# Two fused adapter layers: the first operand of layer 2 in halves, its bias from the tables, and the second adapter slot ahead of two waits

## The chip, the cores and the metric

The kernel runs on one core of a Trainium2 chip. The metric is the time of one execution on the device in microseconds (us); lower is better. The engines are TensorE (PE), VectorE (DVE), ScalarE (ACT), GpSimd (POOL) and SyncE (SP), which issues all DMAs of this kernel.

## What is computed

The input x is 128 x 64 x 1024 in float32. Layer 1 multiplies each batch's 64 channels by a 64 x 64 matrix that the batch's index selects, and adds to x a base product with 8 rank-16 experts of which each row uses its top two. Layer 2 adds to that result a product of two parts: a base product with an adapter that the batch selects (32 of rank 16), and an FFN product whose operands are rounded to fp8.

```python
def _L0_cond_ref(x, weights, condition):
    return jnp.einsum('bct,bcd->bdt', x, weights[condition])
def _L0_ffn_ref(x, W_base, b_base, W_router, A, B):
    ...
    combine = ...   # softmax over 8 experts, top 2, renormalised
    h = jnp.einsum('nd,erd->ner', x_flat, A)
    expert_out = jnp.einsum('ner,eor->no', h * combine[:, :, None], B) * SCALING
    return x_flat @ W_base.T + b_base + expert_out
def _L1_cond_ref(x, adapter_ids, base_weight, base_bias, lora_A_w, lora_B_w):
    result = jnp.einsum('bsd,od->bso', x, base_weight) + base_bias
    h = jnp.einsum('bsd,brd->bsr', x, lora_A_w[adapter_ids])
    return result + jnp.einsum('bsr,bor->bso', h, lora_B_w[adapter_ids])
def _L1_ffn_ref(inp, weight, bias, input_scale, weight_scale):
    x_q, w_q = _quant_fp8(x, 1.0 / input_scale), _quant_fp8(weight, 1.0 / weight_scale)
    return (x_q @ w_q) * (input_scale * weight_scale) + bias

x = x + _L0_ffn_ref(_L0_cond_ref(x, L0_cond_weights, itok_B_0_15), ...)
x = x + _L1_ffn_ref(_L1_cond_ref(x, itok_B_6_15, ...), ...)
```

## The kernel before

The 8192 rows are cut into 64 tiles of 128 rows. Layer 1 runs over all tiles, then layer 2 does. The order on every engine is written out by hand: each engine has its own instruction stream and waits on semaphores, and the first and last tiles of each layer are unrolled around a loop of two tiles.

A product in nearly full precision takes three matmuls per block of 128 input columns: operand and weights are split into a high part in a reduced fp32 format and the remainder. st_h and st_l hold the two parts of the transposed operand, 128 x 1024, in two halves of 512 columns (half 0 feeds blocks k = 0 to 3, half 1 blocks 4 to 7). ACT writes st_h, DVE subtracts to get st_l; hi_done and lo_done count them by half.

Layer 1, one tile on PE: three column groups of 24 matmuls each into bank_g (lines 946 to 948), the next tile's selected 64 x 64 product into bank_t (L929), then nine matmuls that add the experts' output (L973 to L975). DVE evicts the three groups with the residual into x1buf (L812), between them st_l of the next tile (L717), then transposes the result in blocks (L821). SP stores x1buf (L410) and the blocks (L420). POOL adds the base bias (L548) and, in tiles 0 to 13, splits 16 table pieces (8 of the A adapters, 8 of the B adapters) and 24 pieces of layer 2's weights, three pieces a tile. SP stores the table pieces' halves in DRAM.

Layer 2, one tile t on PE: the wait for lo_done[0] and the adapter slot (slot_done), three groups of 24 matmuls (L998 to L1000) each behind the eviction of the tile before (val_done), the wait for b_stack and the adapter's inner product ht, three adapter matmuls (L1043), and 16 FFN matmuls of tile t - 1 (L1008) behind rqt_in. Each main group's h1_ps or main_done is signalled on its last matmul. ACT, for one tile: a share of moving ht (L616), the high halves of the next tile's operand (L669, turned_hi), the three evictions into val (L690). DVE: the fp8 rounding of the tile before (L839 to L857), the adapter's inner product, the output of two tiles before (L873), the low halves of the next operand (L863, turned_lo). POOL: the adapter slot of the next tile (L583, fill_slot) and obuf = x1buf + bias2 (L602). SP: adapter loads (L444, L451), the transposing DMA of rq (L495), the output store (L489), then, behind x1b_done of POOL's L602, the loads for tile t + 2 (L432, L436).

At the seam the last tile of layer 1 has no successor in layer 1. main_done is signalled on the last matmul of its third group (L964); ACT waits for it (L667) and then copies both halves. DVE finishes the evictions and the block transpose, then runs turned_lo(0, 0) (L901). PE's first group of layer 2 waits for lo_done[0] and x1_done[0].

The bias of layer 2's base product is added by two further rows of b_stack, against a row of ones in ht. Before, SP loads it into one partition (L471), ACT takes its high part (L676), DVE the rest (L907), and SP writes two rows into each of two b_stack buffers (L483) behind the wait of L480. PE waits for bias_rows ahead of the first adapter matmul (L1059).

POOL waits for x1_done[2] of the last tile and for bias2 (L590, L592) before its first tile of layer 2, which begins with fill_slot for tile 1.

## Time and profile before

| | us |
|---|---|
| median of 3 runs | 2044.39 (2043.88 to 2045.46) |
| the profiled execution | 2044.62 |
| its span | 2042.8 |
| PE busy | 2017.2 (99%) |
| DVE busy | 1410.8 (69%) |
| POOL busy | 518.9 (25%) |
| ACT busy | 394.0 (19%) |

The span is the part of the profiled execution that the records cover. Busy time of an engine counts its instructions' durations merged; PE's matmuls are pipelined, so that one is issued before the one ahead of it has drained, and a matmul's own duration is about twice its distance to the next. In timelines the first column is the start in us from the span's start.

### The profile page before, as it was taken

The page shows a single profiled execution, that of the slowest core. Times are in us where ns is not written, and L with a number is a line of the kernel's source. Part 1 is how long each engine was busy: PE and PEld are TensorE (multiplying, and loading weights), DVE is VectorE, ACT ScalarE, POOL GpSimd, SP SyncE. Part 2 cuts the span into 40 slices and gives each one's busy share as a digit, 9 for nine tenths or more (in the row PEclk, how much of TensorE's full clock was granted, in tenths as well). Part 3 has the DMA queues.
Part 4 walks back from the last instruction along what each step waited for, and adds up shares of the span by engine and source line. Part 5 has one row for each costly group of instructions (what it writes and reads, how often), then busy time and mean ns, then how long its engine had stood idle before and what let it go on. Part 6 is the DMA issues. An engine that isn't in the chain of part 4 may idle for free.

```text
span 2042.8 us, 36073 instructions
## 1 busy us (share of the span) xinstructions
PE 2017.2 (99%) x12032; PEld 1890.9 (93%) x12032; DVE 1410.8 (69%) x3754; ACT 394.0 (19%) x1084; POOL 518.9 (25%) x470
## 2 busy tenths in 40 slices
PE   6999999999999999999999999999999999999998
PEld 6999999999999999999988888888888888888887
DVE  6787766666655555555557777777777777777777
ACT  3121111111111111111121122112112112211211
POOL 3665311111111111111122223223223222222322
PEclk8999999999999999999999999999999999999999
DMA  7854433344333333333355655665666666566564
GB/s 238 246 172 148 132 108 102 103 122 115 100 95 103 107 104 94 94 109 105 103 165 162 158 159 153 170 162 150 172 159 157 164 164 160 153 172 162 147 173 113
DMA packets 220201, 289.92 MB, mean 142 GB/s; under 512 B 97795, under 2 KB 169477, under 8 KB 220166
## 3 DMA queue, kind: packets, MB, share of 16 engines
q1 hardware_dynamic: 220166, 289.56, 51.2%
q14 instruction: 26, 0.21, 0.0%
q8 instruction: 9, 0.15, 0.0%
HBM read 163.62 MB, written 109.05 MB: 133 GB/s over the span
## 4 chain that ended last, share of the span: by engine, by line
PE 97%; DVE 2%; SPq 1%; DMA 0%; issue 0%; ACT 0%; DVEq 0%; ACTq 0%
PE bank_g L946 13%; PE bank_g L948 13%; PE bank_g L947 13%; PE bank_g L1000 12%; PE bank_g L999 12%; PE bank_g L998 12%; PE bank_f L1008 10%; PE bank_t L929 5%; PE bank_g L973 1%; PE bank_g L974 1%; PE bank_g L975 1%; PE bank_g L1043 1%; SPq L359 0%; DVE st_l L863 0%; DMA wq<-b 0%
## 5 line engine op out<-in xcount | busy, mean ns | idle before, releaser
L946 PE MATMUL bank_g<-w0h,st_h 128*128 128x384 f32 (+1 forms) x1536 | 522.3, 340 | 3.0 <-DVE w0l L727 2.9
L948 PE MATMUL bank_g<-w0h,st_l 128*128 128x384 f32 (+1 forms) x1536 | 521.3, 339 | 0.0
L947 PE MATMUL bank_g<-w0l,st_h 128*128 128x384 f32 (+1 forms) x1536 | 521.0, 339 | 0.0
L998 PE MATMUL bank_g<-w1h,st_h 128*128 128x352 f32 x1536 | 505.7, 329 | 3.8 <-DVE st_l L863 3.8
L1000 PE MATMUL bank_g<-w1h,st_l 128*128 128x352 f32 x1536 | 496.5, 323 | 0.0
L999 PE MATMUL bank_g<-w1l,st_h 128*128 128x352 f32 x1536 | 495.7, 323 | 0.0
L863 DVE TENSOR_TENSOR st_l<-xbuf,st_h 128x512 fp32r<-128x512 f32 x128 | 212.5, 1701 | 189.3 <-ACT st_h L669 189.3
L548 POOL TENSOR_TENSOR xbuf<-xbuf,b_base_sb 128x1024 f32<-128x1024 f32 x64 | 153.9, 2405 | 697.3 <-PE bank_t L929 683.9
L998 PEld LDWEIGHTS bank_g<-w1h,st_h 128*128 128x128 f32 x1536 | 289.1, 188 | 12.5 <-DVE st_l L863 4.4
L946 PEld LDWEIGHTS bank_g<-w0h,st_h 128*128 128x128 f32 x1536 | 289.7, 189 | 3.9 <-DVE w0l L727 3.9
L999 PEld LDWEIGHTS bank_g<-w1l,st_h 128*128 128x128 f32 x1536 | 289.1, 188 | 1.5
L948 PEld LDWEIGHTS bank_g<-w0h,st_l 128*128 128x128 f32 x1536 | 289.7, 189 | 0.0
L947 PEld LDWEIGHTS bank_g<-w0l,st_h 128*128 128x128 f32 x1536 | 289.6, 189 | 0.0
L1000 PEld LDWEIGHTS bank_g<-w1h,st_l 128*128 128x128 f32 x1536 | 289.4, 188 | 0.0
L717 DVE TENSOR_TENSOR st_l<-bank_t,st_h 128x512 fp32r<-128x512 f32 x128 | 87.8, 686 | 249.5 <-ACT st_h L622 249.3
L1008 PE MATMUL bank_f<-wq,rqt 128*128 128x512 bf16 x1008 | 228.6, 380 | 0.0
L602 POOL TENSOR_TENSOR obuf<-x1buf,bias_sb 128x1024 f32<-128x1024 f32 x64 | 177.0, 2765 | 145.6 <-DMA out<-obuf 145.6
L583 POOL TENSOR_TENSOR w1h<-raw,ones 128x128 fp32r<-128x128 f32 x128 | 48.5, 401 | 588.6 <-DMA raw<-a_split 563.9
L1008 PEld LDWEIGHTS bank_f<-wq,rqt 128*128 128x128 bf16 x1008 | 93.7, 98 | 112.1
L315 DVE CAST hwt<-hw_parts 32x64 fp32r<-32x64 f32 x768 | 146.7, 191 | 11.8
L622 ACT ACTIVATE st_h<-bank_t 128x512 fp32r<-128x512 f32 x128 | 76.4, 598 | 314.6 <-PE bank_t L929 314.5
L616 ACT ACTIVATE ht<-h_parts 32x32 fp32r<-32x32 f32 x192 | 43.8, 228 | 482.4 <-DVE h_parts L888 480.9
(79 smaller groups left out, 2078.3 us busy)
## 6 DMA issues: line engine op xcount, KB each, us to landing
xbuf<-x SPq DMA_DIRECT2D x64, 512.0 KB, 4.1
x_scratch<-x1buf SPq DMA_DIRECT2D x64, 512.0 KB, 2.9
x1t_scratch<-x_blocks SPq DMA_DIRECT2D x256, 128.0 KB, 2.3
xbuf<-x1t_scratch SPq DMA_DIRECT2D x64, 512.0 KB, 3.7
x1buf<-x_scratch SPq DMA_DIRECT2D x64, 512.0 KB, 5.2
out<-obuf SPq DMA_DIRECT2D x64, 512.0 KB, 2.7
b_stack<-b_split SPq DMA_DIRECT2D x384, 64.0 KB, 3.7
raw<-a_split SPq DMA_DIRECT2D x128, 128.0 KB, 4.3
```

Source lines behind the costliest of these rows:

```text
L315: last = engine_move(hwt[32 * q:32 * q + 32, :, 32 * a:32 * a + 32], hw_parts[32 * a:32 * a + 32, :, 32 * q:32 * q + 32])
L548: pool.tensor_tensor(xbuf[:, b, :], xbuf[:, b, :], b_base_sb[:, :], ALU.add).then_inc(xb_done, 1)
L602: pool.tensor_tensor(obuf[:, b, :], x1buf[:, b, :], bias2_sb[:, :], ALU.add).then_inc(x1b_done, 1)
L863: last = dve.tensor_tensor(turned(st_l[:, :], h), in_blocks(xbuf[:, b, :], h), turned(st_h[:, :], h), ALU.subtract)
L929: last = pe.matmul(bank_t[:, k // 4, cols], xbuf[:, b, k * P:(k + 1) * P], wbd[:, b, :], start=True, stop=True)
L946: pe.matmul(to, st_h[:, rows], w0h[:, k, cols], start=(k == 0), stop=False)
L947: pe.matmul(to, st_h[:, rows], w0l[:, k, cols], start=False, stop=False)
L948: last = pe.matmul(to, st_l[:, rows], w0h[:, k, cols], start=False, stop=(k == KC - 1))
L998: pe.matmul(to, st_h[:, rows], w1h_k[:, k, cols], start=(k == 0), stop=False)
L999: pe.matmul(to, st_h[:, rows], w1l_k[:, k, cols], start=False, stop=False)
L1000: last = pe.matmul(to, st_l[:, rows], w1h_k[:, k, cols], start=False, stop=(k == KC - 1))
L1008: last = pe.matmul(bank_f[:, h, :], rqt[:, k * P:(k + 1) * P], wq[:, k, h * HALF:(h + 1) * HALF], start=(k == 0), stop=(k == KC - 1))
```

## The change

The operand halves: st_used[h] takes the place of main_done. PE signals it on the fourth and on the eighth block of the third group, ACT waits for it half by half, and turned_lo takes the half as an argument. In the last tile of layer 1 DVE runs turned_lo(0, 0, 0) ahead of the evictions and turned_lo(0, 0, 1) after the first of them, where the other tiles have st_lo. In layer 2 the order on ACT and DVE stays.

The bias: a table unit "C" (8 columns on 128 partitions) joins POOL's pieces after the adapters' tables; its two parts go to DRAM (bias_split), and SP loads both rows of each b_stack buffer from there, ahead of load_turned(1, 1). The splits on ACT and DVE, SP's wait and the four row stores go.

The slot: POOL's waits for x1_done[2] and bias2 move from ahead of its first tile of layer 2 to behind the fill of that tile, ahead of L602.

```diff
+    bias_dram = nc.dram_tensor("bias_split", (2, D), F32, kind="Internal").ap()
...
             pool_units += [("B", r, h) for r in range(LORAS * RANK // P) for h in range(2)]
+            pool_units += [("C", 0, 0)]
             tables = len(pool_units)
...
+                elif kind == "C":
+                    src = base_bias.rearrange("(p c) -> p c", p=P)
+                    to = [bias_dram[s].rearrange("(p c) -> p c", p=P) for s in range(2)]
+                    cols = slice(n * HALF, n * HALF + D // P)
+                    return src, D // P, w1h[:, cols], w1l[:, cols], to
...
-            main_done = sem("main_done")
+            st_used = [sem(f"st_used{h}") for h in range(2)]
...
-                sp.dma_start(bias_raw[:, :], base_bias.rearrange("(a n) -> a n", a=1)).then_inc(bias_loaded, 16)
+                for b in range(2):
+                    sp.dma_start(b_stack[b][3 * LR:STACK, :].bitcast(F32), bias_dram).then_inc(bias_rows, 16)
                 load_turned(1, 1)
...
-                sp.wait_ge(bias_split, 2)
-                for b in range(2):
-                    for s, part in enumerate((bias_h, bias_l)):
-                        sp.dma_start(b_stack[b][3 * LR + s:3 * LR + s + 1, :].bitcast(F32),
-                                     part[:, :].bitcast(F32)).then_inc(bias_rows, 16)
...
                 fill_slot(0, 0, 1)
-                pool.wait_ge(x1_done[2], TILES)
-                pool.wait_ge(bias2_loaded, 16)
                 def tile(t, b, x1_loads, a_loads, stored):
                     if a_loads is not None:
                         fill_slot(t + 1, 1 - b, a_loads)
+                    if stored is None:
+                        pool.wait_ge(x1_done[2], TILES)
+                        pool.wait_ge(bias2_loaded, 16)
...
                     act.wait_ge(turned_loaded[b], 16 * loads)
-                    act.wait_ge(main_done, t + 1)
                     for h in range(2):
+                        act.wait_ge(st_used[h], t + 1)
                         act.activation(turned(st_h[:, :], h), in_blocks(xbuf[:, b, :], h), ACT.Copy)\
                            .then_inc(hi_done[h], 1)
                 turned_hi(0, 0, 1)
-                act.wait_ge(x1_done[2], TILES)
-                act.wait_ge(bias_loaded, 16)
-                act.activation(bias_h[:, :], bias_raw[:, :], ACT.Copy).then_inc(bias_split, 1)
...
+                def turned_lo(t, b, h):
+                    dve.wait_ge(hi_done[h], TILES + t + 1)
+                    dve.tensor_tensor(turned(st_l[:, :], h), in_blocks(xbuf[:, b, :], h),
+                                      turned(st_h[:, :], h), ALU.subtract).then_inc(lo_done[h], 1)
...
                     if more:
                         st_lo(n, 0)
+                    else:
+                        turned_lo(0, 0, 0)
...
                         if g == 0 and more:
                             st_lo(n, 1)
+                        elif g == 0:
+                            turned_lo(0, 0, 1)
...
                     if more:
-                        turned_lo(t + 1, 1 - b)
-                turned_lo(0, 0)
+                        for h in range(2):
+                            turned_lo(t + 1, 1 - b, h)
...
-                dve.wait_ge(bias_split, 1)
-                dve.tensor_tensor(bias_l[:, :], bias_raw[:, :], bias_h[:, :], ALU.subtract).then_inc(bias_split, 1)
...
                         last = pe.matmul(to, st_l[:, rows], w1h_k[:, k, cols], start=False, stop=(k == KC - 1))
+                        if g == 2 and k % (KC // 2) == KC // 2 - 1:
+                            last.then_inc(st_used[k // (KC // 2)], 1)
...
-                    if g == 2:
-                        last.then_inc(main_done, 1)
...
-                        pe.wait_ge(bias_rows, 64)
+                        pe.wait_ge(bias_rows, 32)
```

Layer 1's bank() signals st_used in the same way in its last tile, in place of main_done.

## Rows read from the trace of the kernel before

**Rows 1.** The page: span, and busy time, share and instructions of PE.
```profile
span 2042.8 us, 36073 instructions
...
PE 2017.2 (99%) x12032; PEld 1890.9 (93%) x12032; DVE 1410.8 (69%) x3754; ACT 394.0 (19%) x1084; POOL 518.9 (25%) x470
```
**Rows 2.** Waits of PE: waiter, releaser; us in total, times, longest.
```profile
PE bank_g L998 <- DVE st_l L863: 3.8, 2, 2.5
...
PE bank_g L1043 <- DVE ht L323: 0.3, 1, 0.3
```
**Rows 3.** Timeline of PE at the seam: start, us, operation, idle before.
```profile
1036.33 0.34 PE L948 MATMUL bank_g<-w0h,st_l 128*128 128x384 f32 x1
...
1038.44 0.34 PE L948 MATMUL bank_g<-w0h,st_l 128*128 128x384 f32 x1
...
1039.87 0.34 PE L975 MATMUL bank_g<-b0h,hwt 128*128 128x384 f32 x1
1042.72 0.66 PE L998 MATMUL bank_g<-w1h,st_h 128*128 128x352 f32 x1 [2.50 <-DVE st_l L863]
...
1046.04 0.32 PE L1000 MATMUL bank_g<-w1h,st_l 128*128 128x352 f32 x1
...
1055.79 0.64 PE L1043 MATMUL bank_g<-b_stack,ht 98*128 98x320 f32 x3
1057.76 0.41 PE L998 MATMUL bank_g<-w1h,st_h 128*128 128x352 f32 x1 [1.33 <-DVE st_l L863]
```
**Rows 4.** Windows: length, busy time of each engine, granted PEclk, DMA share, GB/s.
```profile
1042.70:1044.00 1.30, 1.28 (x4) 1.28 (x5) 0.79 (x2) 0.00 (x0) 0.00 (x0) 0.50 0.93 234
...
1056.00:1057.70 1.70, 0.43 (x3) 0.14 (x1) 0.98 (x2) 1.65 (x4) 1.13 (x1) 1.00 0.48 116
```
**Rows 5.** Timeline of DVE: evictions inside layer 1, and at its end.
```profile
1025.17 0.42 DVE L812 TENSOR_TENSOR x1buf<-bank_g,xbuf 128x256 f32<-128x256 f32 x1
...
1026.11 1.01 DVE L812 TENSOR_TENSOR x1buf<-bank_g,xbuf 128x384 f32<-128x384 f32 x2
...
1039.29 1.52 DVE L812 TENSOR_TENSOR x1buf<-bank_g,xbuf 128x256 f32<-128x256 f32 x3 [3.38 <-PE bank_g L975]
```
**Rows 6.** Timeline of SP's queue behind the seam.
```profile
1045.69 3.32 SPq L451 DMA_DIRECT2D b_stack<-b_split  x6
...
1050.00 0.65 SPq L483 DMA_DIRECT2D b_stack<-bias_h  x1
...
1057.21 0.36 SPq L432 DMA_DIRECT2D xbuf<-x1t_scratch  x1
...
1061.83 1.34 SPq L451 DMA_DIRECT2D b_stack<-b_split  x3
```
**Rows 7.** DMA issues near 1048.7 and at 1063.8: KB each, median us to landing.
```profile
b_stack<-b_split SPq DMA_DIRECT2D x2, 64.0 KB, 3.0
...
rqt<-rq SPq DMA_TRANSPOSE x1, 4.1
```
**Rows 8.** Timeline of POOL behind the seam.
```profile
1053.32 0.76 POOL L583 TENSOR_TENSOR w1h<-raw,ones 128x128 fp32r<-128x128 f32 x2 [24.73 <-DMA bias_sb<-bias]
...
1054.75 2.38 POOL L602 TENSOR_TENSOR obuf<-x1buf,bias_sb 128x1024 f32<-128x1024 f32 x1
```
**Rows 9.** Timeline of PE: the FFN block of tiles 1, 5 and 10.
```profile
1069.84 3.63 PE L1008 MATMUL bank_f<-wq,rqt 128*128 128x512 bf16 x16
...
1131.71 3.63 PE L1008 MATMUL bank_f<-wq,rqt 128*128 128x512 bf16 x16
...
1209.28 2.98 PE L1008 MATMUL bank_f<-wq,rqt 128*128 128x512 bf16 x13
```
**Rows 10.** Timeline of POOL and DVE in tiles 5 and 10.
```profile
1131.73 2.36 POOL L602 TENSOR_TENSOR obuf<-x1buf,bias_sb 128x1024 f32<-128x1024 f32 x1 [2.59 <-DMA out<-obuf]
...
1132.10 3.14 DVE L863 TENSOR_TENSOR st_l<-xbuf,st_h 128x512 fp32r<-128x512 f32 x2 [3.32 <-ACT st_h L669]
...
1209.62 2.36 POOL L602 TENSOR_TENSOR obuf<-x1buf,bias_sb 128x1024 f32<-128x1024 f32 x1 [2.80 <-DMA out<-obuf]
```

More of the change, by code:

```diff
@@ L263, in build @@
             bias2_sb = sb("bias2_sb", [P, D], F32, p2)
-            bias_raw = sb("bias_raw", [1, D], F32, p2)
-            bias_h = sb("bias_h", [1, D], F32R, p2)
-            bias_l = sb("bias_l", [1, D], F32R, p2)
             x1_loaded = [sem(f"x1_loaded{b}") for b in range(2)]
@@ L272, in build @@
             bias2_loaded = sem("bias2_loaded")
-            bias_loaded = sem("bias_loaded")
-            bias_split = sem("bias_split")
             bias_rows = sem("bias_rows")
@@ L858, in quantize @@
                        .then_inc(rq_done, 1)
-                def turned_lo(t, b):
-                    for h in range(2):
-                        dve.wait_ge(hi_done[h], TILES + t + 1)
-                        last = dve.tensor_tensor(turned(st_l[:, :], h), in_blocks(xbuf[:, b, :], h),
-                                                 turned(st_h[:, :], h), ALU.subtract)
-                        last.then_inc(lo_done[h], 1)
                 def finish(t, b, bank=bank_f):
@@ L932, in cond, with bank @@
                             last.then_inc(st_ps[k // 4], 1)
-                def bank(g, n, split=True):
+                def bank(g, n, split=True, last_tile=False):
                     cols = slice(G0_START[g], G0_START[g] + G0_WIDTH[g])
@@ L948, in bank @@
                         last = pe.matmul(to, st_l[:, rows], w0h[:, k, cols], start=False, stop=(k == KC - 1))
+                        if g == 2 and last_tile and k % (KC // 2) == KC // 2 - 1:
+                            last.then_inc(st_used[k // (KC // 2)], 1)
                     return last
@@ L958, in tile @@
                             pe.wait_ge(x1_done[g], t)
-                        last = bank(g, n, prior)
+                        last = bank(g, n, prior, not more)
                         if g == 0:
                             last.then_inc(h_ps, 1)
-                        if g == 2 and not more:
-                            last.then_inc(main_done, 1)
                     if more:
@@ L1000, in bank @@
                         last = pe.matmul(to, st_l[:, rows], w1h_k[:, k, cols], start=False, stop=(k == KC - 1))
+                        if g == 2 and k % (KC // 2) == KC // 2 - 1:
+                            last.then_inc(st_used[k // (KC // 2)], 1)
                     return last
@@ L1031, in main @@
                         last.then_inc(h1_ps, 1)
-                    if g == 2:
-                        last.then_inc(main_done, 1)
                 def stacks_in(t, b, loads):
```

## The prediction

> **What bounds the kernel now.** I read the page first: TensorE (PE) is busy 99% of a span of 2042.8 us [rows 1], and the run that the profile belongs to took 2044.62 us, so 1.8 us lie outside the span. A change that touches no matmul can only win back PE's gaps, so the second view is who made PE wait. The change's names stand in one line of it: two waits of the first product of layer 2 (L998) for st_l, 3.8 us together [rows 2]. The third view is PE's timeline at these two places [rows 3]. Layer 1's last matmul is issued at 1039.87, and with the usual 0.17 to 0.18 us between such matmuls the next could go at 1040.05; it goes at 1042.72, 2.67 us late. The second gap lies between tile 0 and tile 1 of layer 2: the three adapter matmuls start at 1055.79 and need some 0.5 us, and the next tile starts at 1057.76 after 1.33 us of idling. The fourth view, the granted clock by stretch, shows a cost that no wait shows: after the first gap the clock is 0.50 (1.2 GHz), after the second it stays 1.00 (2.4 GHz) [rows 4]. From 1046.04 to 1055.79 the remaining 61 of tile 0's 72 matmuls go 0.160 us apart; the first 11 took 3.32 us instead of 1.76, so the low clock cost 1.56 us.
>
> In all the two places hold 2.67 + 1.56 + 1.33 = 5.56 us, 0.27% of the run. What follows on PE is a steady tile: from 1069.84 to 1131.71 four tiles take 15.47 us each [rows 9], with no wait recorded.
>
> **The change part by part.**
>
> Halves made early, at the seam. The last reader of half 0 of st_h (the twelfth matmul of group 2) is issued at 1036.33, that of half 1 at 1038.44 [rows 3]. A bound for copy and subtraction of one half comes from the second gap: main work ends at about 1055.8 and PE goes on at 1057.76, 1.97 us later, with one half made in between. So half 0 is there by 1036.67 + 1.97 = 1038.6 and half 1 by 1038.78 + 1.97 = 1040.8; PE wants them at 1040.05 and, twelve matmuls on, at 1042.0. The first eviction to x1buf, which PE also awaits, ends at 1039.29 + 0.42 = 1039.7 [rows 5]. So PE runs on at 1040.05, without the gap and at the full clock: **-4.2 us** at the end of tile 0's main work, which is then 1040.05 + 72 x 0.160 = 1051.6 instead of 1055.8.
>
> What that costs: VectorE now puts the second subtraction between the evictions, as it does inside layer 1, where that sequence takes 1027.12 - 1025.17 = 1.95 us against 1.52 now [rows 5]. x1_done[2], the block transpose and everything on SP behind them come 0.43 us later.
>
> Bias among the tables. SP loses one small load and, later, four stores of 0.58 to 0.65 us behind a wait, and gains two loads of two rows [rows 6]. A plain load from DRAM takes SP 0.36 us, a bias row from SBUF up to 0.65; I take the first, as these come from DRAM, so the net is +0.4 us (up to +1.0) ahead of the b_stack loads. ScalarE's and VectorE's splits of the bias leave the seam; they stood beside main work and give nothing. The new unit "C" is one more split on POOL and three small DMAs at tile 5 of layer 1, under a whole tile's matmuls: nothing; without that cover it would cost a landing, 3 to 4 us [rows 7]. With 41 units instead of 40 the last piece still falls into tile 13.
>
> **New wait 1, b_stack.** The six loads start at 1045.69 and are issued by 1048.7 [rows 6]; 0.8 us later (1.4 at most) and 3.0 us to land [rows 7] gives 1052.5 (1053.1). PE, 4.2 us sooner, wants them at 1051.6 and stands 0.9 us (1.5). The clock kept through 1.33 us [rows 4], so I charge none.
>
> Second slot sooner. POOL's fill started at 1053.32, released by the landing of bias2, and stood ahead of its addition L602, 1054.75 to 1057.13 [rows 8]. Now the fill goes as soon as group 0 of tile 0 is done, near 1044, and L602 starts with the landing, 1053.3 + 0.8 = 1054.1, and ends at 1056.5.
>
> Halves made early, second gap. Tile 1 can start between 0.5 us after its adapter matmuls (no wait) and 1.97 us after them (as now): 1053.1 to 1054.6. Its first FFN matmul followed its start by 12.08 us (1057.76 to 1069.84), so PE would want the turned rq at 1065.2 to 1066.7.
>
> **New wait 2, rqt.** SP's load_turned of tile 2 waits for L602: it went at 1057.21, now at 1056.6. From there to the end of the adapter loads SP takes 1063.17 - 1057.21 = 5.96 us [rows 6], and the transpose DMA behind them lands 4.1 us after its issue [rows 7]: 1056.6 + 5.96 + 0.1 + 4.1 = 1066.8. That is what ends last: the first FFN block starts at 1066.8 instead of 1069.84, **-3.0 us**. Ends: SP's dearer bias loads make it -2.4; a landing of 3.0 as for b_stack would leave PE bound by its own tile, 1053.7 + 12.08 = 1065.7, **-4.1**.
>
> A page would shorten these landings: the Trainium skill, "DMA: Bandwidth & Descriptors", section "Anatomy of one DMA — SWDGE (gpsimd) path", fits 2.0 us plus bytes over 436 GB/s for one DMA; as an estimate that lands the transpose 1.5 us sooner, and the total below would be about -4.6. These queues are SP's, and the rows say 4.1, so the sum keeps 4.1.
>
> Rest of layer 2. While L602 starts ahead of both halves' subtractions, the pair takes 3.14 us, and L602 drifts against PE: 1131.73 to 1209.62 is 15.58 us a tile [rows 10] against PE's 15.47, and PE slips 0.23 us between 1131.71 and 1209.28 [rows 9]. With half 0 ready 2 us sooner that slip should go: -0.2 to -0.3. The 0.3 us wait on ht in the last tile [rows 2] I put down to the same lateness of VectorE: -0.3 (0 if not). Sum: -3.0 - 0.2 - 0.3 = **-3.5 us**; 2044.62 - 3.5 = 2041.1 for the profiled run, and on the median of 2044.39, **2040.9 us**. With all ends, -2.4 to -4.9.
>
> **The rivals.** (a) The new waits don't form: b_stack and rqt land when PE comes, the gain is 4.1 to 5.3 us, **2039.6**. For it: both misses are within 1.2 us and hang on one landing each. Against: every landing in these rows is 3 us or more, and the chains are SP's, which gets only 0.6 us earlier while PE gets 4.
>
> (b) The gain is given back: the clock falls in the chain of short gaps (0.9, some 0.5, 1.1 us) and costs up to another 1.56 us, or SP's loads are dear and land late; gain 1 to 2 us, **2042.9**. Against: 1.33 us left the clock at 1.00; and a slow tile 1 is partly hidden by the wait for rqt.
>
> (c) Slower: half 1's subtraction now always meets L602, and the loop VectorE, store, L602, VectorE keeps the 15.58 us of rows 10. L602 has some 2.4 us of headroom (1131.73 + 2.36 + 0.6 against half 1's matmul at 1131.71 + 3.5 + 1.9); that lasts 22 tiles, then PE pays 0.11 us in each of some 37: +4.1, **2045.0**. It decides once L602 plus what waits behind it makes the loop longer than 15.47. Against it: then only one subtraction stands behind L602, not two, which takes some 0.6 us out of the loop.
> By the Trainium skill, "SBUF — State Buffer", section "Who interferes with whom", a VectorE operation with two SBUF inputs and a GpSimd operation that reads SBUF exclude each other for a whole instruction; by that rule half 1 loses up to all of L602 in every tile. The pair's 3.14 us agrees with it.
>
> **How the numbers follow.** Forecast 0.62, (a) 0.24, (b) 0.10, (c) 0.04. The predicted time is the forecast's, 2040.9. The three runs before spread over 1.6 us, which goes on top of the ends: 2039.2 to 2042.9. What a measurement can tell here is about 0.2%, 4.1 us: faster by more needs (a) or the top of the forecast, 0.28; slower by more needs a much worse (c), 0.02; within, 0.70.
>
> **What would show it.** Right: L998 of tile 0 goes on without a gap at 1.00; a PE wait on b_stack near 1051.6 and one on rq of about 1 us at the first L1008; that L1008 near 1066.8 on the old clock of the trace; L602 no later against PE over the tiles. Wrong: no wait at that L1008 (then a); a clock of 0.50 in tile 1 or 2 (b); a first adapter matmul of tile 0 later than 1053.5; tiles above 15.47 us late in layer 2 (c).

## The result, and the profile after

The changed kernel takes 2041.71 us (median of 22 runs, 2040.58 to 2046.25) against 2045.43 us for the kernel before, run beside it (22 runs, 2043.88 to 2047.16). The ratio is 0.9986, 95% interval 0.9980 to 0.9992: some 1.6 to 4.1 us faster, 2.9 in the middle; the medians stand 3.7 us apart. The forecast of 2040.9 was 0.8 us too low, inside its range. The profiled execution took 2041.70 us with a span of 2039.5, 3.3 us less than before [rows 1]; the time itself is only 2.9 us less, as 2.2 us now lie outside the span where 1.8 did.

In the page and PE's waits (waiter, releaser; us in total, times, longest), the wait for st_l of [rows 2] is gone and a wait for the turned rq has come:

```profile
span 2039.5 us, 36072 instructions
...
PE 2015.0 (99%) x12032; PEld 1889.0 (93%) x12032; DVE 1352.8 (66%) x3753; ACT 400.1 (20%) x1083; POOL 496.4 (24%) x472
```
```profile
PE bank_f L1004 <- DMA rqt<-rq: 2.1, 1, 2.1
```

Some line numbers differ: L991 to L993 are now the main matmuls of layer 2, L1037 its adapter matmuls, L1004 the FFN, L580 and L599 the slot's fill and obuf's addition on POOL, L453 the adapter loads, L474 the new bias loads and L492 the transposing DMA. In the kernels of the experiments the same operations can stand some lines off; the operands tell them. PE's timeline at the seam and further on, beside [rows 3] and [rows 9]:

```profile
1039.64 0.34 PE L968 MATMUL bank_g<-b0h,hwt 128*128 128x384 f32 x1
1040.00 0.40 PE L991 MATMUL bank_g<-w1h,st_h 128*128 128x352 f32 x1
...
1052.04 0.71 PE L1037 MATMUL bank_g<-b_stack,ht 98*128 98x320 f32 x3 [0.29 <-issue]
1053.14 0.40 PE L991 MATMUL bank_g<-w1h,st_h 128*128 128x352 f32 x1 [0.39 <-ACT val L683]
...
1067.43 3.63 PE L1004 MATMUL bank_f<-wq,rqt 128*128 128x512 bf16 x16 [2.05 <-DMA rqt<-rq]
1129.30 0.61 PE L1004 MATMUL bank_f<-wq,rqt 128*128 128x512 bf16 x2
1206.63 1.69 PE L1004 MATMUL bank_f<-wq,rqt 128*128 128x512 bf16 x7
```

Layer 2 begins 0.36 us after layer 1's last matmul instead of 2.85. The first adapter matmul is 3.75 us sooner than before, the first FFN block only 2.41: 1067.43 against 1069.84. Counted from layer 1's last matmul (0.23 us sooner in this execution; over the thirteen profiles below it lies between 1038.88 and 1040.57, so that is chance), these are 3.52 and 2.18 us. The rest, 0.9 us, comes after the first FFN block.

SP's queue (start, us, operation) shows why part of the first gain was lost again; [rows 6] is its counterpart:

```profile
1044.56 0.64 SPq L474 DMA_DIRECT2D b_stack<-bias_split  x2
...
1046.55 3.32 SPq L453 DMA_DIRECT2D b_stack<-b_split  x6
...
1056.94 0.36 SPq L434 DMA_DIRECT2D xbuf<-x1t_scratch  x1
...
1061.56 2.52 SPq L453 DMA_DIRECT2D b_stack<-b_split  x3
1064.18 1.36 SPq L492 DMA_TRANSPOSE rqt<-rq  x1
```

The last three adapter loads ahead of the transpose take 2.52 us where they took 1.34. On POOL, the fill of the second slot has left the place ahead of the addition [rows 8]:

```profile
1044.22 0.76 POOL L580 TENSOR_TENSOR w1h<-raw,ones 128x128 fp32r<-128x128 f32 x2 [15.85 <-PE bank_g L993]
...
1054.19 2.68 POOL L599 TENSOR_TENSOR obuf<-x1buf,bias_sb 128x1024 f32<-128x1024 f32 x1 [8.49 <-issue]
1128.34 2.38 POOL L599 TENSOR_TENSOR obuf<-x1buf,bias_sb 128x1024 f32<-128x1024 f32 x1 [2.59 <-DMA out<-obuf]
1205.65 2.39 POOL L599 TENSOR_TENSOR obuf<-x1buf,bias_sb 128x1024 f32<-128x1024 f32 x1 [2.95 <-DMA out<-obuf]
```

The addition at 1054.19 now lies beside VectorE's fp8 rounding. It takes 2.68 us instead of 2.38, and one operation of the rounding takes 2.77 us, where in the kernel before, with POOL idle, it took 0.69:

```profile
1054.64 2.77 DVE L845 TENSOR_SCALAR power<-power 128x1024 f32<-128x1024 f32 x1
```

### The profile page after: what moved, and what is told of

Its sections match the earlier page's. It is cut to its first block, busy times and chain, and to the rows that moved or that the text cites. A ratio compares the mean times of both kernels' runs of the same rounds, so it can differ in the third digit from the quotient of the medians.

```text
span 2039.5 us, 36072 instructions
## 1 busy us (share of the span) xinstructions
PE 2015.0 (99%) x12032; PEld 1889.0 (93%) x12032; DVE 1352.8 (66%) x3753; ACT 400.1 (20%) x1083; POOL 496.4 (24%) x472
## 4 chain that ended last, share of the span: by engine, by line
PE 96%; DVE 1%; SPq 1%; issue 1%; DMA 1%; POOL 0%; ACT 0%; DVEq 0%; ACTq 0%
PE bank_g L939 13%; PE bank_g L941 13%; PE bank_g L940 13%; PE bank_g L993 12%; PE bank_g L992 12%; PE bank_g L991 12%; PE bank_f L1004 11%; PE bank_t L922 5%; PE bank_g L966 1%; PE bank_g L967 1%; PE bank_g L968 1%; PE bank_g L1037 1%; SPq L361 0%; DMA wq<-b 0%; SPq L453 0%
## 5 line engine op out<-in xcount | busy, mean ns | idle before, releaser
L991 PE MATMUL bank_g<-w1h,st_h 128*128 128x352 f32 x1536 | 505.3, 329 | 0.4 <-ACT val L683 0.4
L993 PE MATMUL bank_g<-w1h,st_l 128*128 128x352 f32 x1536 | 495.9, 323 | 0.0
L991 PEld LDWEIGHTS bank_g<-w1h,st_h 128*128 128x128 f32 x1536 | 288.6, 188 | 8.3 <-issue 1.0
L734 DVE TENSOR_TENSOR st_l<-xbuf,st_h 128x512 fp32r<-128x512 f32 x128 | 143.2, 1119 | 227.5 <-ACT st_h L666 227.3
L993 PEld LDWEIGHTS bank_g<-w1h,st_l 128*128 128x128 f32 x1536 | 288.9, 188 | 0.0
L1004 PE MATMUL bank_f<-wq,rqt 128*128 128x512 bf16 x1008 | 228.6, 380 | 2.1 <-DMA rqt<-rq 2.1
L1004 PEld LDWEIGHTS bank_f<-wq,rqt 128*128 128x128 bf16 x1008 | 93.7, 98 | 114.4 <-DMA rqt<-rq 2.3
L599 POOL TENSOR_TENSOR obuf<-x1buf,bias_sb 128x1024 f32<-128x1024 f32 x64 | 153.2, 2394 | 184.8 <-DMA out<-obuf 176.3
L580 POOL TENSOR_TENSOR w1h<-raw,ones 128x128 fp32r<-128x128 f32 x128 | 48.9, 403 | 568.3 <-DMA raw<-a_split 552.5
L666 ACT ACTIVATE st_h<-xbuf 128x512 fp32r<-128x512 f32 x128 | 80.9, 632 | 340.7 <-PE bank_g L993 337.1
```

Source lines behind the costliest of these rows:

```text
L599: pool.tensor_tensor(obuf[:, b, :], x1buf[:, b, :], bias2_sb[:, :], ALU.add).then_inc(x1b_done, 1)
L734: dve.tensor_tensor(turned(st_l[:, :], h), in_blocks(xbuf[:, b, :], h), turned(st_h[:, :], h), ALU.subtract).then_inc(lo_done[h], 1)
L991: pe.matmul(to, st_h[:, rows], w1h_k[:, k, cols], start=(k == 0), stop=False)
L993: last = pe.matmul(to, st_l[:, rows], w1h_k[:, k, cols], start=False, stop=(k == KC - 1))
L1004: last = pe.matmul(bank_f[:, h, :], rqt[:, k * P:(k + 1) * P], wq[:, k, h * HALF:(h + 1) * HALF], start=(k == 0), stop=(k == KC - 1))
```

## The experiments

**Theory.** The path from the seam to the first FFN block is a maximum of two: PE's own work, and the chain x1_done, SP's loads, POOL's addition, SP's loads again, transpose. The change shortens PE's work by some 4 us and the chain by far less, so the time goes by the chain and each part alone is worth little. **Rivals:** the parts add up; the wait for rq is a chance of one execution; what the tiles gain later comes from elsewhere.

All kernels are read by three stretches of one profiled execution: A from layer 1's last matmul to the first adapter matmul, B to the first FFN matmul, both from that last matmul, and C from the first FFN matmul to the end of the span. The ratio is to the kernel before, run beside each.

| kernel | A | B | C | ratio, 95% interval |
|---|---|---|---|---|
| before | 15.92 | 29.97 | 972.96 | 1 |
| changed | 12.40 | 27.79 | 972.07 | 0.9986 (0.9980 to 0.9992) |
| after_again | 12.43 | 28.23 | 973.55 | 0.9988 (0.9979 to 0.9997) |
| after_third | 12.30 | 27.43 | 973.82 | 0.9988 (0.9979 to 0.9997) |
| no_bias_part | 17.22 | 32.95 | 971.92 | 1.0004 (0.9995 to 1.0013) |
| late_seam | 16.00 | 29.70 | 971.84 | 0.9990 (0.9981 to 0.9999) |
| no_slot_part | 12.35 | 32.79 | 971.96 | 1.0009 (1.0000 to 1.0018) |
| halves_only | 16.14 | 32.00 | 971.83 | 1.0001 (0.9992 to 1.0010) |
| late_steady | 12.52 | 27.76 | 972.65 | 0.9988 (0.9979 to 0.9997) |
| bias2_sooner | 14.00 | 27.41 | 971.90 | 0.9992 (0.9983 to 1.0001) |
| late_seam_fill | 14.46 | 28.15 | 971.89 | 0.9983 (0.9974 to 0.9992) |
| turn_between | 12.38 | 25.98 | 974.44 | 0.9987 (0.9978 to 0.9996) |
| fill_wait | 12.28 | 27.55 | 972.17 | 0.9982 (0.9973 to 0.9991) |

By their times only no_bias_part, no_slot_part and halves_only are set apart from the changed kernel, halves_only just so; the other intervals overlap its own, and the verdicts there rest on the stretches of one profile each. Between the three executions of the changed kernel A differs by 0.13 and B by 0.8. In the profiles of all kernels with their steady tiles as changed and no low clock or wait behind the first FFN block, C lies between 971.83 and 972.17.

### The changed kernel again: is the late transpose a chance of one execution?

> The changed kernel once more. In its first profile one adapter load behind the seam took SyncE 1.55 us to issue where such loads take 0.3 to 0.4, and the wait of the first FFN block for rqt was 2.05 us, not the 1.1 that I worked out. Theory (an accident of that run): here no load takes over 0.5 us, the transpose is issued near 1063.0 instead of 1064.18, the wait is 0.9 to 1.3 us and the first L1004 stands near 1066.5. Rival (it belongs to the kernel, a queue that is full there): the 1.55 us stands at the same load again and the wait stays at 2 us. Time in both cases 2.5 to 4 us under the kernel before.

> The changed kernel on the same chip as the run beside it, for the comparison and for a third look at the wait for rqt. Theory (SyncE's stall at one of tile 1's DMAs belongs to the kernel): one of the DMAs issued between 1060 and 1065 takes 0.9 to 1.3 us longer than its like, the wait for rqt is 1.6 to 2.5 us; where it is near the upper end the clock falls to 0.50 behind it and the first FFN block takes 1.6 us longer. Rival (the stall comes and goes): a wait of 0.9 to 1.3 us. 2.4 to 4 us under the kernel before.

The edit is none. SP takes 2.21 and 2.24 us over the last three loads, so the slow issue belongs to the kernel. It stands in the same three loads in fill_wait, late_seam_fill and late_steady below (2.40 to 2.61 us), and is absent in the kernel before, no_bias_part, halves_only and late_seam (1.33 to 1.34). In after_third:

```profile
1061.86 2.24 SPq L453 DMA_DIRECT2D b_stack<-b_split  x3
```

But something else differs: PE's timeline, then the windows from there (length, busy time of PE, PEld, DVE, ACT, POOL; granted clock, DMA share, GB/s), of after_again:

```profile
1067.45 5.09 PE L1004 MATMUL bank_f<-wq,rqt 128*128 128x512 bf16 x15 [2.46 <-DMA rqt<-rq]
```
```profile
1069.00:1071.00 2.00, 2.00 (x6) 0.76 (x5) 2.00 (x1) 0.00 (x0) 1.44 (x1) 0.50 0.00 0
```

of after_third:

```profile
1067.48 5.31 PE L1004 MATMUL bank_f<-wq,rqt 128*128 128x512 bf16 x16 [1.82 <-DMA rqt<-rq]
```
```profile
1069.00:1071.00 2.00, 2.00 (x6) 0.73 (x5) 2.00 (x1) 0.00 (x0) 1.94 (x1) 0.50 0.00 0
```

and of the first profile, the same stretch:

```profile
1067.40:1069.00 1.60, 1.57 (x8) 0.74 (x9) 1.57 (x2) 0.00 (x0) 1.60 (x1) 1.00 0.00 0
```

In two of three executions the granted clock is 0.50 (1.2 GHz) in the FFN block behind the wait; in the first it is 1.00 (2.4 GHz). The next FFN block follows 17.19 and 17.14 us later instead of the steady 15.47 of [rows 9], so the low clock costs 1.67 to 1.72 us. C shows it too: 973.55 and 973.82 against 972.07.

### The parts, each taken back

no_bias_part: the bias split at the seam, as before.

```diff
-            pool_units += [("C", 0, 0)]
...
-                for b in range(2):
-                    sp.dma_start(b_stack[b][3 * LR:STACK, :].bitcast(F32), bias_dram).then_inc(bias_rows, 16)
+                sp.dma_start(bias_raw[:, :], base_bias.rearrange("(a n) -> a n", a=1)).then_inc(bias_loaded, 16)
...
+                sp.wait_ge(bias_split, 2)
+                for b in range(2):
+                    for s, part in enumerate((bias_h, bias_l)):
+                        sp.dma_start(b_stack[b][3 * LR + s:3 * LR + s + 1, :].bitcast(F32),
+                                     part[:, :].bitcast(F32)).then_inc(bias_rows, 16)
...
```

The splits on ACT and DVE and PE's wait for four row stores come back with it.

> The changed kernel with the bias split and stored at the seam as before; halves and slot as changed. Theory (each of SyncE's chains sets a floor under the seam): the four bias rows land only near 1056.0, so the first adapter matmul waits for them until then instead of starting at 1052.04, with some 4 us of idling, the clock falls to 0.50 behind it, and the first L1004 stands at about 1069.1 against 1067.43: 1.7 us (up to 3 with the clock) of the gain go. Rival (the halves alone bring the gain, the bias part only tidies): within 0.4 us of the changed kernel.

PE's timeline and the clock behind it:

```profile
1057.35 1.22 PE L1052 MATMUL bank_g<-b_stack,ht 98*128 98x320 f32 x3 [5.09 <-DMA b_stack<-bias_l]
```
```profile
1058.00:1060.00 2.00, 1.88 (x6) 1.45 (x6) 0.53 (x1) 1.42 (x3) 0.00 (x0) 0.50 0.61 203
```

PE comes some 4 us sooner than before and stands 5.09 us for the bias rows; after that wait the clock is 0.50. B is 4.7 to 5.5 us longer than in the three profiles of the changed kernel, where 1.7 to 3 was expected. The whole gain is gone and the ratio is 1.0004. The edit that looks like tidying is needed for the gain: in the kernel before, the four row stores were just early enough for a late PE (the last is issued at 1051.95 and lands 3.7 us later, PE comes at 1055.79).

late_seam: the halves of the seam as before, those of layer 2 as changed.

```diff
-                        act.wait_ge(st_used[h], t + 1)
+                        act.wait_ge(st_used[1 if isinstance(t, int) and t == 0 else h], t + 1)
...
-                    else:
-                        turned_lo(0, 0, 0)
...
-                        elif g == 0:
-                            turned_lo(0, 0, 1)
...
+                for h in range(2):
+                    turned_lo(0, 0, h)
```

> The changed kernel with the operand of layer 2's first tile made as before, both halves behind the last matmul of layer 1's third group and VectorE's part behind the evictions and the block transpose; everything else as changed. Theory (the floor under the first FFN block is SyncE's chain to rqt): TensorE loses 2.5 to 2.7 us at the seam and 1.5 us to the clock of 0.50, first adapter matmul near 1055.6 instead of 1052.04, but the wait for rqt (2.05 us) vanishes, so that the first L1004 stands at about 1068.7: 1.3 us over the changed kernel. Rival (the seam's gap and clock add up): 4.2 us over it, about the time of the kernel before.

```profile
1043.00 0.43 PE L990 MATMUL bank_g<-w1h,st_h 128*128 128x352 f32 x1 [2.50 <-DVE st_l L734]
```
```profile
1044.00:1046.00 2.00, 2.00 (x10) 2.00 (x9) 0.00 (x0) 0.00 (x0) 0.00 (x0) 0.57 0.85 204
```

The gap of [rows 3] and the low clock behind it (0.57 in the windows from 1044 to 1048) are back, and A is 3.6 us longer. Yet B is 29.70, only 1.5 to 2.3 us over the three profiles of the changed kernel, near the 1.3 expected. Of what the halves win at tile 0, about half reaches the FFN block; the chain takes the rest.

no_slot_part: POOL waits for x1_done and bias2 ahead of the fill again.

```diff
+                pool.wait_ge(x1_done[2], TILES)
+                pool.wait_ge(bias2_loaded, 16)
                 def tile(t, b, x1_loads, a_loads, stored):
                     if a_loads is not None:
                         fill_slot(t + 1, 1 - b, a_loads)
-                    if stored is None:
-                        pool.wait_ge(x1_done[2], TILES)
-                        pool.wait_ge(bias2_loaded, 16)
```

> The changed kernel with POOL's two waits back ahead of its fill of the second slot. Theory: the fill starts with the landing of bias2 near 1054.1, so tile 1 of layer 2 starts near 1055.7 instead of 1053.14 (a wait of 2.5 to 3 us on w1l), POOL's addition ends 1.4 us later, load_turned of tile 2 goes near 1058.3, and the first L1004 stands 1.0 to 1.4 us later than in the changed kernel. Rival (the slot was in time anyway, as PE did not wait for it before): no difference over 0.3 us.

B is 4.6 to 5.4 us longer than in the changed kernel's three profiles, far more than the 1.0 to 1.4 expected. PE waits for the slot, and POOL and DVE show why:

```profile
1058.40 0.63 PE L991 MATMUL bank_g<-w1h,st_h 128*128 128x352 f32 x1 [5.70 <-POOL w1l L580]
```
```profile
1054.27 1.35 POOL L580 TENSOR_TENSOR w1h<-raw,ones 128x128 fp32r<-128x128 f32 x2 [25.90 <-DMA bias_sb<-bias]
1055.58 2.71 POOL L580 TENSOR_TENSOR w1l<-raw,ones 128x128 fp32r<-128x128 f32 x2
1058.26 2.55 POOL L599 TENSOR_TENSOR obuf<-x1buf,bias_sb 128x1024 f32<-128x1024 f32 x1
```
```profile
1055.40 1.30 DVE L847 TENSOR_TENSOR val<-val,power 128x1024 f32<-128x1024 f32 x1
1056.73 1.31 DVE L849 TENSOR_TENSOR rounded<-val,power 128x1024 bf16<-128x1024 f32 x1
...
1058.62 2.75 DVE L860 TENSOR_TENSOR rq<-rounded,nan_or 128x1024 bf16<-128x1024 bf16 x1
```

With PE sooner, the fill now meets the fp8 rounding. w1h's two pieces take 1.35 us instead of 0.76, w1l's 2.71, and the rounding's last operation takes 2.75 beside the addition instead of 0.69 (in after_again). The clock is 0.50 behind the 5.70 us wait, and the transpose goes late.
By the Trainium skill, "SBUF — State Buffer", section "Who interferes with whom", a VectorE operation with two SBUF inputs contends with a GpSimd operation that reads SBUF, for a pair of ports that is locked exclusively. These rows agree: the 2.75 us of the rounding's last operation lie beside the 2.55 us of POOL's addition.

halves_only: the edits of no_bias_part and no_slot_part together, which leaves the kernel before with the halves alone.

> The kernel before with the halves alone: bias split and stored at the seam, POOL's waits ahead of the fill of the second slot. Theory (the halves move TensorE ahead of chains that stay where they are): bias rows near 1057 and POOL's fill and addition, which now meet VectorE's rounding, leave the first L1004 at 31 to 33 us behind layer 1's last matmul (before 29.97), with the clock at 0.50 behind the waits; only the 0.9 us of the steady part is gained: 0 to 2 us slower than the kernel before. Rival (each part brings its own share): 1 to 2 us faster than the kernel before.

```profile
1056.71 1.22 PE L1052 MATMUL bank_g<-b_stack,ht 98*128 98x320 f32 x3 [4.00 <-DMA b_stack<-bias_l]
```

B is 32.00, 2 us more than before, and the ratio is 1.0001, although C, at 971.83, keeps the gain of the later tiles. The parts don't add up: that rival falls.

late_steady: in layer 2 both halves wait for the last reader again, the seam as changed.

```diff
-                        act.wait_ge(st_used[h], t + 1)
+                        act.wait_ge(st_used[h if isinstance(t, int) and t == 0 else 1], t + 1)
```

> The changed kernel, but inside layer 2 ScalarE waits with both halves for the last matmul of group 2, as before; the seam's halves stay early. Theory (half 0 behind POOL's addition makes the loop of VectorE, store and addition longer than TensorE's tile): from the first L1004 of layer 2 to the end of the span it takes 972.9 us instead of 971.9 (before 972.96), POOL's addition drifts 0.1 us a tile against L1004 until it starts 0.4 us behind it, TensorE slips some 0.3 us on the way, and the last tile takes 15.9 instead of 15.5 us. Up to the first L1004, within 0.4 us of the changed kernel, since that waits for rqt. Rival (the part at the seam put the loop ahead, and the order inside layer 2 does nothing): 972.0 us and an addition that stays 1 us ahead of L1004.

POOL's addition and PE's FFN block in tiles 7 and 10:

```profile
1159.50 2.35 POOL L599 TENSOR_TENSOR obuf<-x1buf,bias_sb 128x1024 f32<-128x1024 f32 x1 [2.56 <-DMA out<-obuf]
...
1206.25 2.36 POOL L599 TENSOR_TENSOR obuf<-x1buf,bias_sb 128x1024 f32<-128x1024 f32 x1 [2.59 <-DMA out<-obuf]
```
```profile
1159.55 2.75 PE L1004 MATMUL bank_f<-wq,rqt 128*128 128x512 bf16 x12
...
1206.13 3.19 PE L1004 MATMUL bank_f<-wq,rqt 128*128 128x512 bf16 x14
```

The addition goes from 0.05 us ahead of the FFN block to 0.12 behind it within three tiles, and those tiles take 15.51, 15.47 and 15.60 us; in the changed kernel it stays 0.96 to 0.98 ahead (1128.34 and 1129.30, 1205.65 and 1206.63). The last tile takes 15.89 us instead of 15.50. C is 972.65, 0.58 more than in the changed kernel's first profile and 0.5 to 0.8 more than in the others at the full clock; the times of the runs don't tell the two kernels apart.

### What the chain to the first FFN block hangs on

bias2_sooner: the load of bias2, which releases POOL's addition, goes ahead of the second adapter's loads.

```diff
-                for j in range(PER_TILE):
-                    load_b(adapter(0, j), 0, j)
+                load_b(adapter(0, 0), 0, 0)
...
+                load_b(adapter(0, 1), 0, 1)
```

> The changed kernel with one order changed on SyncE: bias2 is loaded between the first and the second adapter's b_stack loads instead of behind both. Theory (the first FFN block waits for the chain bias2, POOL's addition, load_turned of tile 2, adapter loads, transpose of rq): bias2 goes near 1048.1 instead of 1049.97, POOL's addition starts near 1052.3 instead of 1054.19, load_turned of tile 2 goes 1.5 us sooner, the wait for rqt (2.05 and 2.46 us) falls under 0.7, and the first L1004 comes 1.2 to 1.6 us sooner after layer 1's last matmul (27.8 and 28.2 us in the changed kernel), though the first adapter matmul waits 0.4 us longer for b_stack. Rival (the transpose is late because of SyncE's own stall of 0.9 to 1.2 us at one DMA there, beside which the chain has slack): less than 0.4 us sooner.

```profile
1053.99 0.71 PE L1037 MATMUL bank_g<-b_stack,ht 98*128 98x320 f32 x3 [1.88 <-issue]
```
```profile
1048.29 0.37 SPq L479 DMA_DIRECT2D bias_sb<-bias  x1
...
1049.42 1.29 SPq L453 DMA_DIRECT2D b_stack<-b_split  x3
...
1061.85 2.32 SPq L492 DMA_TRANSPOSE rqt<-rq  x1
```

The wait for rq is gone, but a wait of 1.88 us has come ahead of the first adapter matmul, where 0.4 us on top of the changed kernel's 0.29 was expected. The profile names no releaser for it; the second adapter's loads are issued up to 1050.7 and land 3.4 to 3.5 us later, so it is put down to them. B is 27.41, not the 1.2 to 1.6 us less that were expected, and no better time follows. The slow issue on SP is there again, in the transpose itself (2.32 us instead of 1.36).

turn_between: in tile 1 the transpose goes between the first and the second adapter's loads.

```diff
-                def tile(t, b, first, lag, more):
+                def tile(t, b, first, lag, more, lead=False):
...
-                    if not first:
+                            if lead and j == 0:
+                                sp.wait_ge(s_const, 32)
+                                sp.wait_ge(rq_done, t)
+                                turn_rq(rqt, range(KC)).then_inc(rqt_in, 16)
+                    if not first and not lead:
...
-                tile(1, 1, False, False, 2)
+                tile(1, 1, False, False, 2, True)
```

> The changed kernel with one order changed on SyncE, in tile 1 of layer 2 alone: the transpose of rq goes between the first and the second adapter's loads for tile 2, not behind both. Theory (TensorE stands at the first FFN block only because that transpose is queued behind six loads on SyncE, which have time): the transpose goes as soon as VectorE has rq, near 1061.2 instead of 1063.5 to 1064.2, the wait for rqt (2.05 and 2.46 us) falls to 0.5 or less, and the first L1004 stands 25.6 to 26.3 us behind layer 1's last matmul (27.8 and 28.2 in the changed kernel); the second adapter of tile 2 lands near 1067, its slot is filled by 1068.7 when tile 2 wants it. 1.5 to 2.2 us under the changed kernel. Rival (the wait moves on: the slot or the loads for tile 2 are then late): the first L1004 as early, but a wait of 1.5 to 2 us at tile 2's first product, and the time of the changed kernel.

```profile
1066.06 3.63 PE L1008 MATMUL bank_f<-wq,rqt 128*128 128x512 bf16 x16 [0.24 <-DMA rqt<-rq]
...
1070.53 0.43 PE L995 MATMUL bank_g<-w1h,st_h 128*128 128x352 f32 x1 [0.84 <-POOL w1l L584]
...
1083.90 1.47 PE L1008 MATMUL bank_f<-wq,rqt 128*128 128x512 bf16 x6 [1.10 <-DMA rqt<-rq]
```

The transpose is issued at 1061.63, right behind the rounding, and the first FFN block comes 1.5 to 2.3 us sooner than in the changed kernel's profiles (B 25.98), which shows that SP's order held it up. The next one follows 17.84 us later: the fill for tile 2 now meets the rounding (its pieces take 1.21 and 2.18 us), PE waits 0.84 us for the slot and 1.10 for the next rq. The time is that of the changed kernel, not the 1.5 to 2.2 us less that the theory gave. The wait moves on, as the rival had it.

### The price of the clock

late_seam_fill: late_seam, with matmuls for nothing in the gap at the seam.

```diff
+                for _ in range(12):
+                    pe.matmul(bank_f[:, 0, :], wq[:, 0, 0:P], wq[:, 0, HALF:D], start=True, stop=True)
```

> The kernel with the late seam, and 12 matmuls of 512 columns on TensorE in the gap of some 2.5 us (into a bank that is free there; they are work on top, for nothing). Theory (the clock falls for want of matmuls in the gap, and that costs as much as a row shows): the first L998 of layer 2 comes within 0.2 us of where it was, tile 0 takes 11.6 us to its adapter matmuls instead of 13.16, and the first L1004 comes 1.2 to 1.6 us sooner, at 28.2 to 28.5 us behind layer 1's last matmul of work. Rival (the chain to rqt hides the clock too): the first L1004 within 0.4 us of the late seam's 29.70.

```profile
1040.46 2.54 PE L980 MATMUL bank_f<-wq 128*128 128x512 bf16 x11
1042.90 0.43 PE L992 MATMUL bank_g<-w1h,st_h 128*128 128x352 f32 x1
```
```profile
1043.00:1045.00 2.00, 2.00 (x13) 2.00 (x14) 0.67 (x2) 0.00 (x0) 0.00 (x0) 1.00 0.93 237
```

The gap is as long as in late_seam (layer 2 begins 2.84 us after layer 1's last matmul in both), but the clock stays 1.00, and tile 0's main work takes 11.62 us instead of 13.16. The clock alone is worth 1.54 us here, of which all reaches B (28.15 against 29.70). The ratio of 0.9983 can't be told from the changed kernel's, with the gap left open.

fill_wait: the changed kernel, with eight such matmuls ahead of tile 1's wait for rq.

```diff
+                    if lag == 1:
+                        for _ in range(8):
+                            pe.matmul(bank_f[:, 0, :], wq[:, 0, 0:P], wq[:, 0, HALF:D], start=True, stop=True)
```

> The changed kernel with 8 matmuls of 512 columns for nothing (1.74 us, into the bank that the first FFN block then starts afresh) on TensorE ahead of the wait of tile 1 of layer 2 for rqt. Theory (the wait of 1.8 to 2.5 us there lets the clock fall to 0.50 in some executions, two profiles of three, and each time the FFN block and tile 2 take 1.6 to 1.7 us longer): the first L1004 stands where it was, 27.4 to 28.2 us behind layer 1's last matmul, the next one 15.47 us later in every profile, no stretch there below 1.00, and from the first L1004 to the end it takes 971.9 to 972.1 us; the runs spread less and their median is about 1 us below the changed kernel's 2041.7 to 2042.8. Rival (the clock falls for another reason, since it held behind 2.05 us and fell behind 1.82): 17.1 us between the first two FFN blocks also here, and the time of the changed kernel.

```profile
1064.34 1.90 PE L1063 MATMUL bank_f<-wq 128*128 128x512 bf16 x8
1066.43 3.63 PE L1004 MATMUL bank_f<-wq,rqt 128*128 128x512 bf16 x16 [0.19 <-DMA rqt<-rq]
```
```profile
1069.00:1071.00 2.00, 2.00 (x12) 1.59 (x11) 2.00 (x1) 0.00 (x0) 0.95 (x1) 1.00 0.00 0
```

The clock is 1.00 behind the wait, the next FFN block follows 15.49 us later, and C is 972.17, where the executions with a low clock have 973.55 and 973.82. The median is 2041.75, with 11 runs from 2040.72 to 2042.90, where the changed kernel's runs reach 2046.25. The ratio of 0.9982 has an interval that overlaps the changed kernel's, so a better time is not shown. Nor does one profile show that the matmuls kept the clock, since it also held in one of three without them; late_seam_fill, beside late_seam, is the clearer case.

## Why the prediction was right or wrong

**The gap at the seam: right.** PE goes on after 0.36 us at the full clock, and the first adapter matmul comes 3.52 us sooner, counted from layer 1's last. late_seam brings back both the gap and the low clock.

**Costs on SP: near.** The two bias loads take 0.64 us where 0.72 was reckoned. x1_done came 0.8 us later instead of 0.43 (SP's store of x1buf starts 1.77 us after layer 1's last matmul, 0.97 before). The new unit on POOL costs nothing that shows: layer 1's last matmul stands at 1039.87 to 1040.57 in the three kernels without it and at 1038.88 to 1040.16 in the ten profiles with it.

**New wait 1, on b_stack: formed, mis-sized.** The wait ahead of the adapter matmuls is 0.29 us, not 0.9. The profile names no releaser; by time it is the last b_stack load, issued near 1049.5, which landed in 2.3 us and not in 3.0:

```profile
b_stack<-b_split SPq DMA_DIRECT2D x1, 64.0 KB, 2.3
```

By the Trainium skill, "DMA: Bandwidth & Descriptors", section "Anatomy of one DMA — SWDGE (gpsimd) path", its fit gives as an estimate 2.15 us for 64 KB and 2.6 us for the transpose's 256 KB. These DMAs are SP's. The first figure is near the 2.3 here, though not near the 3.0 of [rows 7]; the transpose took 3.2 in this profile, 4.1 before [rows 7], so for it the measurement decides.

**Slot and second gap: right.** The addition started at 1054.19 (1054.1 predicted), tile 1 at 1053.14, the sooner of the two bounds. no_slot_part shows what it was worth beside the halves, some 5 us of B, which the prediction did not price.

**New wait 2, on rq: the step that failed, by its size.** The mechanism held: the transpose behind SP's loads is what ends last (turn_between, late_seam). The forecast reckoned -3.0 us at the first FFN block; it measured -2.2 from layer 1's last matmul (-2.4 on the trace's time axis). Three terms were mis-sized. From load_turned to the last adapter load SP took 1056.94 to 1064.08, 7.14 us, where the 5.96 of the kernel before was carried over: +1.18, nearly all in one issue. The landing was 3.2 us, not 4.1. And load_turned went at 1056.94, not 1056.6, mostly since the addition took 0.30 us longer beside the rounding. The sum is 1066.8 + 0.34 + 1.18 - 0.9 = 1067.4, as measured. Since PE, not held by b_stack, came sooner, its wait was 2.05 us instead of 1.1.

**"The clock kept through 1.33 us, so I charge none": wrong for part of the executions.** That was argued for a short wait at b_stack. The row shows the wait itself; behind it, from 1057.70 to 1061.00, the clock of the kernel before is 1.00 too, so the reading holds, but a longer wait stood at rq. In two of three profiles the clock fell behind it and took back 1.67 to 1.72 us of the 2.2: rival (b), which was given 0.10, is what these executions show, with its mechanism, its sign (a clock of 0.50 in tile 1 or 2) and nearly its price. How often the clock falls over all runs is not shown. At 1.7 us it can make up only a part of the changed kernel's spread of 5.7 us.

**Layer 2's later tiles: right, and too small.** The first FFN block to the end of the span is 0.9 us shorter, 0.5 predicted. The slip up to tile 10 is gone (77.33 us from 1129.30 to 1206.63, 77.57 before: -0.24), the wait for ht in the last tile too: that tile takes 15.50 us, 15.97 before. late_steady gives most of it back (+0.58), so it is the halves' work. 0.2 us has no single place.

**Rivals (a) and (c): out.** PE waits for rq in every profile of the changed kernel; the addition does not drift against PE.

**The 1.8 us outside the span: carried over without a reason, and wrong.** In every run on record of a kernel with the bias among the tables 2.10 to 2.23 us of the time lie outside the span; in every run of the kernel before, no_bias_part and halves_only it is 1.76 to 1.88. So that part costs some 0.35 us outside what the records cover. What it is stays open.

So the total came out near in part by luck. For the profiled run 2041.1 was forecast and 2041.70 measured: 0.8 us less at the first FFN block and 0.4 outside the span stood against 0.4 more in the later tiles and 0.2 ahead of the seam, which is chance. The median lies 0.8 us above the forecast, between it and rival (b)'s 2042.9; but the forecast started from a median of 2044.39 over three runs, and 22 runs put the kernel before at 2045.43, so that as a difference the forecast of 3.5 us lies between the 2.9 of the ratio and the 3.7 of the medians. The range is narrower than its own working: ends of 2.5 us and a spread of 1.6 make 4.1 us, and it spans 3.7.

## What to carry to other kernels

Where two chains meet at one point, a part that shortens one of them is worth only the distance to the other, and parts that shorten both pay only together: here the bias part or the slot part left out took the whole gain, and the seam's halves left out took some of it. The length of a stretch in an in-order queue is not safe to carry over into a new schedule: here 5.96 us became 7.14 by one issue that no row before had shown, and all of that reached the engine that waited. Moving a transfer forward in that queue moved the wait in both kernels that tried it. If a wait can't be closed, a few matmuls for nothing can keep TensorE's clock through it; at the seam this brought B to 28.15, where closing the gap gave 27.43 to 28.23.

## What the runs showed of the hardware

- **The clock behind a wait does not go by the wait's length alone.** It fell to 0.50 behind waits of 1.82 us (after_third), 2.46 (after_again) and 2.50 [rows 3, 4], and held at 1.00 behind 2.05 (the first profile), 1.88 (bias2_sooner) and 1.33 (the kernel before). What tells them apart no run here showed. Once low, it cost 1.54 us at the seam and 1.67 to 1.72 in the FFN block.
- **One issue on SP can take 1.55 us where its neighbours take 0.3 to 0.4.** In the changed kernel's profile, SP's row and the DMA view of 1061 to 1062 stand side by side:

```profile
1062.03 1.55 SPq L453 DMA_DIRECT2D b_stack<-b_split  x1
```
```profile
q1 hardware_dynamic: 156, 0.24, 86.7%
q8 instruction: 1, 0.02, 9.7%
```

  A packet of an instruction queue lies in the microsecond ahead of the slow issue; in after_third (1062 to 1063) and no_slot_part (1067 to 1068) one lies beside it as well. But in the kernel before and in late_seam one lies in 1064 to 1065, at the end of a transpose whose issue took its usual 1.37 and 1.36 us. That SP waits for its own next instructions is a guess from this, not shown: the view doesn't say which engine the packet is for.
- **POOL's and DVE's operations stretch beside each other.** A pair of the fill's pieces took 0.76 us alone and 2.71 beside the rounding, and the rounding's last operation, with two inputs, 0.69 alone and 2.75 beside POOL's addition (no_slot_part). An operation with one input shows it too: L845 took 2.77 us beside the addition in the changed kernel; before, without it, it took 0.69.
